# A new instruction order on TensorE, VectorE and ScalarE for a graph attention layer

### Which function is being tuned?

```python
h = jnp.maximum(_layernorm(x, axis=-1), 0.0)            # x: (4096, 128)
logx = logmap0(h, c)                                    # arccosh and a norm per row
Wx = logx[:, 1:] @ W_gcn
fun7 = proj(expmap0(concat([0, Wx]), c), c)
h_in = logmap0(fun7, c)
h = h_in @ W_att
e = h @ a_att[:F_] + (h @ a_att[F_:]).T
att = jnp.where(adj > 0, e, MASK_FILL)                  # adj: (4096, 4096)
att = softmax(att, axis=1)
h_prime = att @ h
emb = proj(elu(h_prime), c)
out = expmap0(sigmoid(logmap0(emb, c)), c)
return x + out
```

### What was edited?

The written order of ScalarE, VectorE and TensorE is new, one step at a time. `squares`, `scale`, `prepare_vector` and `masks` become generators that can be cut anywhere; the column steps are split in `columns`, `shift`, `inverses` and `weights_of` with semaphores of their own. The sizes and the arithmetic stay the same. TensorE has 6 idle products in place of 17, the sums for the mean stand right after transposes(5) (first half) and after high_part(3) (second half), low_part(1) stands ahead of high_part(3), and some waits are added (`w2_ready`, `c_split` and `iq_ready` in the sums). The diff, cut:

```diff
             high(0)
-            squares(0)
-            for g in range(1, SPLIT):
-                high(g)
-                squares(g)
-                if g == SPLIT - 1:
-                    lengths(0)
-                keep_zT(g - 1)
+            some(square_steps, 5)
+            high(1)
+            some(square_steps, 3)
+            keep_zT(0)
+            some(square_steps, 1)
+            high(2)
+            some(square_steps, 3)
+            keep_zT(1)
+            some(square_steps, 3)
+            weights_squares()
+            some(square_steps, 1)
+            high(3)
+            lengths(0)
+            high(4)
             roots(0)
-            high(4)
+            some(square_steps, 1)
+            keep_zT(2)
             logarithms(0)
             keep_zT(3)
-            squares(4)
+            some(square_steps, 4)
             high(5)
+            some(square_steps, 2)
             keep_zT(4)
             weights_of(0)
-            weights_squares()
-            squares(5)
             high(6)
+            some(square_steps, 2)
             keep_zT(5)
-            squares(6)
+            some(square_steps, 1)
             high(7)
-            corrections(0)
+            some(scale_steps, 3)
+            some(square_steps, 2)
+            some(scale_steps, 2)
             keep_zT(6)
             lengths(1)
+            some(scale_steps, 1)
             roots(1)
+            some(scale_steps, 2)
+            logarithms(1)
             keep_zT(7)
-            logarithms(1)
-            corrections(1)
+            some(scale_steps, 3)
+            squared_probes(0)
+            some(scale_steps, 3)
             weights_of(1)
-            corrections(2)
-            corrections(3)
-            corrections(4)
-            corrections(5)
+            some(scale_steps, 1)
+            squared_probes(1)
             mean_column(0)
-            corrections(6)
-            corrections(7)
+            some(scale_steps, 9)
             mean_row(0)
-            squared_probes(0)
-            squared_probes(1)
-
+            some(scale_steps, 8)
...
+            def shift():
+                dve.wait_ge(max_made, 1)
+                dve.tensor_reduce(negD[:, :], pMax, AX.X, ALU.max, negate=True).then_inc(d_ready, 1)
+
+            def inverses(b):
+                q, chain = batch(b), inverse_chain
+                dve.wait_ge(probed, PARTS[b + 1])
+                dve.wait_ge(c_ready, b + 1)
                 chain.start(dve.reciprocal(ic[:, q], c[:, q]))
                 yield
-                if b == 0:
-                    dve.wait_ge(max_made, 1)
-                    dve.tensor_reduce(negD[:, :], pMax, AX.X, ALU.max, negate=True).then_inc(d_ready, 1)
-                    yield
                 chain.end()
                 chain.start(dve.tensor_scalar(iq[:, q], ic[:, q], IC_SCALE, None, ALU.mult))
                 yield
                 chain.end()
-                if b == 1:
-                    yield from inverses(q, chain)
+                chain.start(dve.tensor_copy(zhi[:, q, 0], iq[:, q]))
+                yield
+                chain.end()
+                dve.tensor_tensor(zlo[:, q, 0], iq[:, q], zhi[:, q, 0], ALU.subtract).then_inc(iq_ready, 1)
+                yield
+
+            def weights_of(b):
+                q, chain = batch(b), weight_chain
+                dve.wait_ge(c_ready, b + 1)
                 dve.wait_ge(p_ready, b + 1)
                 chain.start(dve.scalar_tensor_tensor(w[:, q], pp[:, q], W_SCALE, c[:, q], ALU.mult, ALU.mult))
                 yield
                 chain.end()
                 dve.tensor_copy(whi[:, q], w[:, q]).then_inc(w_ready, 1)
                 yield
-                if b == 0:
-                    yield from inverses(q, chain)
                 dve.wait_ge(w_ready, b + 1)
                 dve.tensor_tensor(dw[:, q], w[:, q], whi[:, q], ALU.subtract)
                 chain.start(dve.reciprocal(rw[:, q], whi[:, q]))
                 yield
                 chain.end()
                 dve.tensor_tensor(delta[:, q], dw[:, q], rw[:, q], ALU.mult).then_inc(delta_ready, 1)
-
-            def masks(t):
-                if t % GT == 0:
-                    dve.wait_ge(adj_in[t // GT], 16)
-                    dve.wait_ge(w_ready, part(t // GT) + 1)
-                dve.tensor_scalar(mask[:, t, :], raw[:, t, :], 0.0, whi[:, t:t + 1], ALU.is_gt,
-                                  ALU.mult).then_inc(masks_ready, 1)
+                yield
+
+            def masks(g):
+                dve.wait_ge(adj_in[g], 16)
+                dve.wait_ge(w_ready, part(g) + 1)
+                for t in range(g * GT, (g + 1) * GT):
+                    dve.tensor_scalar(mask[:, t, :], raw[:, t, :], 0.0, whi[:, t:t + 1], ALU.is_gt,
+                                      ALU.mult).then_inc(masks_ready, 1)
+                    yield
 
...
             low(6)
             some(second, 1)
+            some(square_steps, 1)
             low(7)
             some(second, 1)
-            run(squares(7), islice(second, 2))
             corrections(0)
-            run(masks_of(1), islice(second, 0))
-            some(second, 3)
-            third, fourth = masks_of(2), masks_of(3)
-            run(islice(third, 2), islice(second, 2))
-            some(second, 3)
-            run(third, islice(second, 2))
-            run(fourth, islice(second, 4))
-            some(second, 2)
+            some(square_steps, 1)
+            some(second, 1)
+            some(mask_steps, 3)
+            some(second, 1)
+            some(mask_steps, 1)
+            some(second, 1)
+            some(mask_steps, 1)
+            some(second, 1)
+            some(mask_steps, 1)
+            some(second, 1)
+            some(mask_steps, 1)
+            some(second, 1)
+            some(mask_steps, 1)
+            some(second, 1)
             corrections(1)
-            run(masks_of(4), second)
-            for _ in second:
-                pass
-            run(masks_of(5), islice(checks, 2))
+            some(second, 1)
+            some(mask_steps, 1)
+            some(second, 1)
+            some(mask_steps, 1)
+            some(inverse1, 1)
+            some(mask_steps, 1)
+            some(inverse1, 1)
+            some(mask_steps, 1)
+            some(inverse1, 1)
+            some(second, 1)
+            some(inverse1, 1)
+            some(second, 1)
             corrections(2)
+            some(weight1, 3)
+            some(mask_steps, 1)
+            some(weight1, 1)
+            some(mask_steps, 3)
             corrections(3)
-            run(masks_of(6))
+            some(mask_steps, 2)
             corrections(4)
+            some(checks, 1)
+            some(mask_steps, 2)
+            some(checks, 2)
             corrections(5)
-            run(masks_of(7))
+            some(mask_steps, 1)
             corrections(6)
+            some(mask_steps, 5)
+            some(checks, 1)
+            some(mask_steps, 2)
             corrections(7)
-            for _ in checks:
-                pass
-
+            some(checks, 1)
...
             def probes(g):
+                if g == 0:
+                    pe.wait_ge(probe_ready, 1)
...
             def sum_of_all(n):
+                pe.wait_ge(c_split, part(n) + 1)
+                pe.wait_ge(iq_ready, part(n) + 1)
...
-            def low_part(n, corrected):
-                pe.wait_ge(lo2_ready, corrected)
+            def low_part(n):
+                pe.wait_ge(lo2_ready, n + 1)
                 for t in range(n * GT, (n + 1) * GT):
-                    neighbours(t, zlo2[:, t, :], mask[:, t, :], False, False)
-
-            def last_low():
-                pe.wait_ge(lo2_ready, GROUPS)
-                for t in range(TILES - GT, TILES):
                     last = neighbours(t, zlo2[:, t, :], mask[:, t, :], False, t == TILES - 1)
-                last.then_inc(summed, 1)
+                return last
 
...
+            idle_products(1)
             transposes(0)
             pe.wait_ge(w_in, 16)
             pe.matmul(pWa, waT_s, a2[:, 1:2], start=True, stop=True).then_inc(wa2_made, 1)
+            idle_products(1)
             transposes(1)
             pe.wait_ge(wa2_ready, 1)
             pe.matmul(pV, wgT_s, wa2[:, :], start=True, stop=True).then_inc(v_made, 1)
             pe.matmul(pW2, wgT_s, wa_s, start=True, stop=True).then_inc(w2_made, 1)
             transposes(2)
-            pe.wait_ge(probe_ready, 1)
             probes(0)
             probes(1)
-            idle_products(2)
             transposes(3)
             probes(2)
-            idle_products(4)
             probes(3)
+            idle_products(1)
             transposes(4)
+            maximum()
             idle_products(1)
-            maximum()
-            probes(4)
-            idle_products(1)
-            transposes(5)
             pe.wait_ge(wsq_ready, 1)
             pe.matmul(pWsq, ones[:, :], wsq[:, :], start=True, stop=True).then_inc(wsq_made, 1)
-            idle_products(3)
```

(203 more changed lines are left out.)

22 lines of the change are left out of this document (13 added, 9 removed).

### Where does the old version spend its time?

How to read it: one execution, slowest core, us unless ns; L and a number is a source line. 1 busy time by engine, 2 the same in 40 slices (tenths; PEclk the granted TensorE clock), 3 DMA queues, 4 the chain that set the end, 5 groups by cost and what they waited for, 6 DMA issues and landing times.

```text
span 59.9 us, 1129 instructions; the slowest of 8 cores (59.1 to 59.9 us)
## 1 busy us (share of the span) xinstructions
PE 36.2 (60%) x307; PEld 20.5 (34%) x307; DVE 43.9 (73%) x208; ACT 42.7 (71%) x166; POOL 13.9 (23%) x37
## 2 busy tenths in 40 slices
PE   0000556958996699998999799999969500000000
PEld 0000554942614383473473364344427400000000
DVE  0069998999999999999999999997015992119400
ACT  2605799999999999999959899970044679993000
POOL 4300299800004000000041773068000000063000
PEclk9999999999999955899999999999999965555555
DMA  0699989999999999999999992000000000000330
GB/s 0 184 199 197 296 291 310 191 167 172 161 167 169 161 167 164 172 172 164 164 183 180 150 169 55 0 0 0 5 0 0 0 0 0 0 11 0 93 102 2
DMA packets 2889, 6.92 MB, mean 116 GB/s; under 512 B 320, under 2 KB 832, under 8 KB 2880
## 3 DMA queue, kind: packets, MB, share of 16 engines
q0 software_dynamic: 1152, 4.19, 43.8%
q1 hardware_dynamic: 1584, 2.49, 15.1%
q10 hardware_dynamic: 144, 0.13, 0.7%
HBM read 10.75 MB, written 0.26 MB: 184 GB/s over the span
## 4 chain that ended last, share of the span: by engine, by line
DVE 50%; PE 20%; ACT 14%; DMA 5%; issue 3%; DVEq 0%
PE bank L923 16%; DVE sb_z L514 9%; DVE sb_arena L533 7%; DVE sb_pairs L508 6%; DVE sb_arena L658 6%; DMA sb_xs<-x 5%; DVE sb_e L775 2%; ACT sb_decay L435 2%; ACT sb_arena L309 2%; ACT sb_decay L450 2%; ACT sb_arena L297 2%; ACT sb_zT L303 2%; DVE sb_res L815 1%; PE bank L929 1%; DVE sb_zlo L663 1%
## 5 line engine op out<-in xcount | busy, mean ns | idle before, releaser
L909 PE MATMUL bank<-sb_id,sb_arena 128*128 128x128 f16 x64 | 6.8, 275 | 7.7 <-DVE sb_arena L533 7.6
L336 ACT ACTIVATE sb_zlo<-sb_arena,sb_delta 128x128 f16<-128x128 f16 x32 | 9.8, 386 | 0.2 <-DVE sb_delta L652 0.2
L658 DVE TENSOR_SCALAR sb_arena<-sb_raw,sb_whi 128x512 f16<-128x512 bf16 x32 | 9.7, 337 | 0.0
L508 DVE BATCH_NORM_STATS2 sb_pairs<-sb_xs 128x6 f32<-128x256 f32 x16 | 6.4, 421 | 3.6 <-DMA sb_xs<-x 3.6
L923 PE MATMUL bank<-sb_arena 128*128 128x512 f16 x32 | 8.4, 394 | 0.2 <-DVE sb_arena L658 0.2
L909 PEld LDWEIGHTS bank<-sb_id,sb_arena 128*128 128x128 f16 x64 | 5.3, 124 | 9.2 <-issue 6.6
L309 ACT ACTIVATE sb_arena<-sb_z 128x127 f32<-128x127 f32 x28 | 8.2, 295 | 0.0
L303 ACT ACTIVATE sb_zT<-bank 128x1024 f16<-128x1024 f16 x8 | 8.0, 1005 | 0.0
L923 PE MATMUL bank<-sb_arena,sb_zlo 128*128 128x512 f16 x32 | 7.7, 379 | 0.3 <-DVE sb_zlo L663 0.3
L514 DVE TENSOR_SCALAR sb_z<-sb_xs,sb_pairs 128x128 f32<-128x128 f32 x32 | 7.8, 281 | 0.0
L297 ACT ACTIVATE sb_arena<-sb_z 128x512 f16<-128x512 f32 x8 | 5.0, 622 | 3.1 <-DVE sb_z L514 3.1
(11 more groups left out here) (136 smaller groups left out, 66.2 us busy)
## 6 DMA issues: line engine op xcount, KB each, us to landing
sb_raw<-adj POOLq DMA_DIRECT2D x8, 512.0 KB, 17.5
sb_xs<-x SPq DMA_DIRECT2D x7, 256.0 KB, 6.2
sb_w_all<-weights SPq DMA_DIRECT2D x1, 257.0 KB, 5.3
out<-sb_res SPq DMA_DIRECT2D x2, 128.0 KB, 2.8
sb_xs<-x ACTq DMA_DIRECT2D x1, 128.0 KB, 3.0
sb_xs<-x SPq DMA_DIRECT2D x1, 128.0 KB, 2.8
```

What stands on the lines that cost most here:

```text
L336: last = act.activation(zlo2[:, t, :], zhi[:, t, :], ACT.Copy, scale=delta[:, t:t + 1])
L508: dve.bn_stats(pairs[:, k, :], pair(xs, k, 0)).then_inc(stats_ready, 1)
L658: dve.tensor_scalar(mask[:, t, :], raw[:, t, :], 0.0, whi[:, t:t + 1], ALU.is_gt, ALU.mult).then_inc(masks_ready, 1)
L909: last = pe.transpose(pZT[g % 2][:, n * P:(n + 1) * P], split[:, g * GT + k, half, :], id16[:, :])
```

### What were the times without the change?

| | |
|---|---|
| measured time | 62.49 us |
| span of the profiled execution | 59.9 us (slowest core; the others 59.1 us and more) |
| measured times beside that span | 62.49, 62.81 and 62.41 us; the profiled execution has no time of its own but the span |
| TensorE busy | 36.2 us (60%) |
| VectorE busy | 43.9 us (73%) |
| ScalarE busy | 42.7 us (71%) |
| GpSimd busy | 13.9 us (23%) |
| idle products (L957), 17 | 6.7 us busy |
| masks (L658), 32 | 9.7 us busy |
| high products (L923, from sb_arena alone), 32 | 8.4 us busy |
| low products (L923, from sb_zlo too), 32 | 7.7 us busy |
| scaling (L336), 32 | 9.8 us busy |
| corrections (L663), 8 | 3.1 us busy |

### What was expected?

VectorE bounds up to 33.0 us, then TensorE: second weights at 33.5 plus 9.0 us end the aggregate at 42.5 us, 42.7 with gaps, 1.6 us sooner; less 0.3 us queue loss, 62.5 - 1.3 = 61.2 us, range 60.3 to 62.9.

### Did it help?

The kernel now needs 3.7% less time.

The changed kernel takes 60.24 us (median of four runs, 60.0 to 60.51); the kernel before took 62.65 us in the four runs beside it. The ratio is 0.963, with a 95% interval of 0.957 to 0.969: 2.4 us, or 3.7%, less.

A forecast was written before the change was run, and what follows sets the result against it.

The forecast's parts named there:

- what TensorE owes behind the second half's weights: TensorE's tail: four low products and 32 sums (1.65 us) leave; 40 wide products and the small one stay, about 9.0 us.
- when the second weights come: ScalarE's second-half exponential about 1.6 us later, near 33.0 us, with about 1 us to spare; second weights at 33.5 us.
- 0.3 us of loss in the in-order queues: In-order queues: a column step that waits now holds up masks, losing part of the gain, counted as 0.3 us.
- Up to 33.0 us VectorE sets the pace: Kernel before: VectorE, busy almost without a gap, makes the second half's weights last; TensorE sets the pace 33.4 to 44.3 us.
- worth nothing by themselves: TensorE before 29 us: dropping 11 of 17 idle products gains nothing, since they stood where TensorE had room.
- The rival, the clock: TensorE at half clock for the tail's first 6 us: 3 us more, about 64 us; slower by over 1% got 0.18.

### Why was the prediction right or wrong?

The forecast was 61.2 us with a range of 60.3 to 62.9 us. The direction came true; the gain is nearly twice the forecast one, and the measured 60.24 us lies just under the range.

The main cause. From 26.6 us to the finished aggregate TensorE works without a wait that the profile lists, and it has less to do in that stretch. On the slowest cores of the two kernels the stretch from the first idle product behind the last transposes to the first copy of the aggregate lasts 15.30 us (26.60 to 41.90), and before it was 17.62 us (26.70 to 44.32). TensorE in the kernel before, core 4:

```profile
26.70 0.81 PE L957 MATMUL bank<-sb_id 128*128 128x512 f16 x3
28.15 1.08 PE L923 MATMUL bank<-sb_arena 128*128 128x512 f16 x4 [0.21 <-DVE sb_arena L658]
33.40 1.04 PE L923 MATMUL bank<-sb_arena,sb_zlo 128*128 128x512 f16 x4 [0.33 <-DVE sb_zlo L663]
```

Of the 2.32 us between, 0.78 us are the first half's 32 narrow sums, which now run between transposes and probes from 21.9 us on; 0.43 us are two idle products less at 0.22 us; what remains, 1.1 us, are waits of TensorE that are gone. The timeline lists only 0.21 and 0.33 us of them as idle. The rest shows in the starts of its rows: where nothing waits, the row behind four wide products starts 0.87 us after them and the one behind eight probes 0.20 us after them. Added up over the stretch, TensorE's rows start 1.5 us late by that measure before, and 0.4 us late in the changed kernel.

With four low products and 32 sums held back until the second weights were there, and nothing else changed, the kernel took 61.72 us (0.991 of the kernel before, where the changed kernel takes 0.963), and the aggregate came 1.59 us later: that placement alone carries about two thirds of the gain. With the early part of TensorE's old order put back, idle products included, the aggregate came 0.99 us later, of which a part is a wait that this run itself made. So the two shares can't simply be added.

- Right: what TensorE owes behind the second half's weights. The prediction said that four low products and 32 sums, 1.65 us, leave the tail and that 9.0 to 9.2 us stay. Measured, the 40 wide products and the small one take 9.23 us (32.65 to 41.88 us), and the stretch from the weights to the copy went from 11.48 to 9.58 us, since TensorE is still in its sums for 0.32 us when the weights are converted. Holding those two items back gave 1.58 us of the 1.90 us; the remaining 0.32 us is the wait of the kernel before for its correction of group 1 (0.33 us in its timeline).
- Wrong: when the second weights come. "Six scalings at 0.304 us plus 0.4 us, less its wait of 0.66 us, make that exponential about 1.6 us later". It came 0.33 us later (31.35 to 31.68 us, medians), and the weights, which were put at 33.5 us, came at 32.30 us, 0.51 us sooner than before. The sum counted one wait of ScalarE as room and no other. Summed over its timeline from its first operation to that exponential, ScalarE idled 1.57 us in ten pieces before (0.66, 0.38 and 0.15 us the largest), much the same on every core. On the changed kernel it idled 0.26 to 0.43 us in five pieces on seven cores, and 0.12 us in four pieces on the slowest one, whose first operation started late: 1.2 us less by the medians. A wait also costs more than its gap: scalings in a row start 0.29 us apart, but where the engine then waits, the last one runs out its full 0.39 us, so five waits less are worth an estimated 0.5 us more. Then 2.1 us of added work (six scalings at 0.29 us, 0.35 us for the squared probe) less 1.2 us of gaps less 0.5 us is 0.4 us, near the measured 0.33 us. The exponential still set the weights (VectorE waited 0.18 us for it on the slowest core), so this mis-sized term put the weights 1.2 us too late.
- Wrong: 0.3 us of loss in the in-order queues, where a column step holds up masks. Ahead of the second weights VectorE's longest wait is 0.18 us on the slowest core, for ScalarE's exponential, and 0.4 us on any core, for the last probes on core 2; no such loss shows.
- The balance: the weights 1.2 us sooner than forecast, the stretch behind them 0.4 us longer than the 9.2 us, and the 0.3 us of loss not found. That is 1.1 us, the difference between the gain of 1.3 us that was forecast and the 2.4 us measured.
- Incomplete: "Up to 33.0 us VectorE sets the pace", carried over to the changed kernel with the second weights as the point from which TensorE owes. In the changed kernel the chain that ended last is on TensorE alone from 26.15 us on, and no core shows a wait of TensorE between 27 and 41 us. By that chain, still sooner weights alone would have given nothing.
- Wrong in a small way: that dropping 11 of 17 idle products is "worth nothing by themselves". In the kernel before, it alone cost 0.6% (62.42 for 62.11 us), since the product for the maximum, from which the softmax shift is made, then took 0.79 us in place of 0.49 us. In the new orders the places of the idle products count the other way: with the early part of the old TensorE order put back, VectorE waited 0.2 to 0.8 us on seven cores for the probes that stand behind four idle products. With TensorE's whole old order the second weights came 0.36 us later, so that much of their 0.51 us hangs on TensorE's order.
- The rival, the clock, is half right. The prediction feared that TensorE would be at half speed in the first 6 us of the tail. It was not: from 28 us on every wide product has its full-speed duration on all eight cores. Ahead of that it did run slower than before. On all eight cores of the changed kernel eight transposes take 1.03 to 1.06 us and the product for the maximum 0.75 to 0.80 us up to 20 us, and full speed comes between 21 and 27 us (core 2 fell back once more, up to 28 us); in the kernel before it comes between 16 and 19 us (two cores fell back for a while, one of them the core that the prediction read 0.68 from).
- What the slower stretch costs in the changed kernel was not tested. An estimate: counted from ScalarE's first operation, the first copy comes after 36.2 to 36.7 us on the four cores where the last transposes are at full speed (0.61 or 0.62 us), and after 36.8 to 36.9 us on the four where they are not (0.89 to 1.01 us), so some 0.3 us (in the kernel before it comes after 39.1 to 39.2 us on every core).
- That a fall in the tail costs more is shown by the new TensorE order on the old orders of the other two engines: a wait of 1.7 us, then a granted clock of 0.60 between 33 and 37 us, four wide products in 1.89 in place of 1.04 us, and 1.2 us lost on three cores of eight.

The three orders are one thing. The new TensorE order alone (with one group of probes moved) took 64.34 us, 3.4% more than the kernel before; the new orders without TensorE's took 69.29 us; those without ScalarE's took 66.43 us. Each engine's new order serves at the moment at which another one's asks. ScalarE has its two copies of the mean ahead of its late scalings, so TensorE's sums must come early; VectorE corrects early, so ScalarE must scale early. VectorE's old order with the other two new ones wasn't run, so its own share stays open.

### What carries over to other kernels?

With in-order engines, put the work that needs nothing late (here sums and corrections of the first half) into the stretch in which the bounding engine would wait, and then check that this engine's waits are gone from there to the end. When an order on one engine is changed, look for the instructions of the others that stand ahead of long work and wait for it: two small copies of ScalarE that waited 2.53 and 2.40 us held up seventeen scalings, and that kernel lost more than the change gave. And when you cost more work ahead of a point, first add up all the idle pieces ahead of it, with the tail of each operation that runs out before a wait: they pay first.

### What was not expected of the hardware?

TensorE ran at half speed where the granted clock read 1.00. In the kernel before with just 6 idle products, on core 0, the two windows below have clock 1.00 (behind the length: TensorE, its weight loads, VectorE, ScalarE and GpSimd busy, then the clock). The maximum's product in them took 0.79 us and eight transposes 1.03 us; with 17 idle products they took 0.49 us and 0.62 us.

```profile
17.00:20.00 3.00, 1.97 (x18) 1.43 (x19) 2.97 (x17) 2.91 (x12) 0.71 (x3) 1.00 1.04 178
20.00:23.00 3.00, 2.67 (x22) 1.83 (x21) 2.85 (x15) 2.85 (x13) 0.00 (x0) 1.00 1.06 160
```

The changed kernel shows both speeds on its slowest core, while the column reads 1.00 from 9 to 42 us:

```profile
20.77 1.01 PE L1024 MATMUL bank<-sb_id,sb_arena 128*128 128x128 f16 x8
25.12 0.62 PE L1024 MATMUL bank<-sb_id,sb_arena 128*128 128x128 f16 x8
```

Nor is it a matter of few idle products: with all 17 of them, eight transposes take 1.01 to 1.06 us on every core up to 15 us, again at a column of 1.00 from 9 us on. In these traces the column shows the falls that come after a first stretch at full speed (0.68 and 0.75 between 20 and 26 us on core 4 of the kernel before, where eight transposes took 1.03 us again), and misses the slow stretch ahead of it. What differs between 6 and 17 idle products is how busy TensorE was: six idle products more stood between 13 and 18 us in the kernel before, and full speed began at 16 to 19 us there, and after 25 us with six. So the clock is read from the duration of one known shape beside the column of granted clock. The Trainium skill, page "TensorE: Matmul & The Clock Gate", section "Seeing it yourself", warns in the same sense that traced clock events have been seen to be unreliable; these traces agree, with 1.03 us for 0.62 us at a granted clock of 1.00.
